# Moving the state sum of a chunked scan from a TensorE identity product to a VectorE addition

**Profiler page.** The page is one execution under the profiler, slowest core; times in us unless marked ns, Lnnn a source line. Parts: engine busy times, 40 slices in busy tenths (PEclk is TensorE's granted clock), DMA queues, the critical chain, the costliest instruction groups (busy, mean ns, idle before and its releaser), DMA issues.

```text
span 756.2 us, 10367 instructions; the slowest of 8 cores (742.7 to 756.2 us)
## 1 busy us (share of the span) xinstructions
PE 609.0 (81%) x3062; PEld 280.8 (37%) x3062; DVE 396.5 (52%) x407; ACT 350.5 (46%) x416; POOL 184.7 (24%) x244
## 2 busy tenths in 40 slices
PE   1669899739468868998799989994887887887885
PEld 1434344314123323443344434442443443433432
DVE  3578866514035444452333332356787687777761
ACT  3749875604144444654133200005556656656752
POOL 3796012365651301000000000004223223224210
PEclk9998999959779989999999999996999999999998
DMA  8937989896599999422899985749799898999801
GB/s 226 281 84 120 164 146 162 169 266 237 200 181 188 200 169 184 120 85 92 190 267 311 255 167 143 164 112 239 200 154 208 196 187 172 191 167 195 196 29 55
DMA packets 126196, 133.69 MB, mean 177 GB/s; under 512 B 82688, under 2 KB 91136, under 8 KB 125632
## 3 DMA queue, kind: packets, MB, share of 16 engines
q1 hardware_dynamic: 107936, 88.64, 48.9%
q0 software_dynamic: 18208, 44.39, 32.9%
HBM read 94.02 MB, written 45.61 MB: 185 GB/s over the span
## 4 chain that ended last, share of the span: by engine, by line
PE 30%; issue 21%; POOL 15%; ACT 11%; DMA 11%; DVE 4%; SPq 3%; DVEq 2%; ACTq 0%; POOLq 0%
PE PA L835 16%; POOL xsd L601 5%; ACT SQJ L1079 4%; PE PZ L748 4%; POOL WE L582 4%; ACT GGN L1095 4%; DMA XR<-x 4%; PE PA L731 3%; DMA WT<-wx 3%; POOL RMS L678 2%; DVE GG L1333 2%; ACT YB L1067 2%; DMA XTT<-xsd 2%; SPq L442 2%; DVEq L1332 2%
## 5 line engine op out<-in xcount | busy, mean ns | idle before, releaser
L1128 DVE SCALAR_TENSOR_TENSOR ACC<-XB,CF,ACC 128x1024 f32<-128x1024 bf16 x108 | 138.8, 1286 | 141.5 <-ACT ACC L979 132.3
L731 PE MATMUL PA<-XN,WT 128*128 128x512 bf16 x576 | 139.4, 396 | 16.0 <-DMA WT<-wx 13.3
L748 PE MATMUL PZ<-WZ,XN 128*128 128x512 bf16 x512 | 121.7, 391 | 37.1 <-DMA WZ<-wz 17.0
L835 PE MATMUL PA<-WE,XTT 128*128 x624 | 138.9, 385 | 6.5 <-issue 4.1
L920 PE MATMUL PZ<-WOUT,GTT 128*128 128x512 bf16 x512 | 115.9, 385 | 0.4 <-ACT GTT L1074 0.4
L1288 DVE CAST YST<-PA 128x1024 bf16<-128x1024 f32 x39 | 47.8, 1225 | 96.0 <-PE PA L835 92.4
L835 PEld LDWEIGHTS PA<-WE,XTT 128*128 128x128 bf16 x624 | 61.7, 99 | 83.4 <-issue 13.5
L731 PEld LDWEIGHTS PA<-XN,WT 128*128 128x128 bf16 x576 | 57.1, 101 | 90.3 <-issue 31.4
L748 PEld LDWEIGHTS PZ<-WZ,XN 128*128 128x128 bf16 x512 | 50.5, 100 | 104.2 <-issue 49.5
L996 ACT ACTIVATE ZST<-PZ 128x512 bf16<-128x512 f32 x64 | 36.8, 598 | 86.2 <-DMA szd<-ZST 40.1
L1067 ACT CAST YB<-PA 128x1024 bf16<-128x1024 f32 x32 | 32.1, 1003 | 92.3 <-PE PA L891 92.3
(11 more groups left out here) (129 smaller groups left out, 632.8 us busy)
## 6 DMA issues: line engine op xcount, KB each, us to landing
WE<-we POOLq DMA_DIRECT2D x64, 256.0 KB, 20.0
ysd<-YST SPq DMA_DIRECT2D x39, 256.0 KB, 3.6
XR<-x SPq DMA_DIRECT2D x16, 512.0 KB, 17.4
sxd<-SXF SPq DMA_DIRECT2D x32, 256.0 KB
szd<-ZST SPq DMA_DIRECT2D x64, 128.0 KB
WOS<-wo SPq DMA_DIRECT2D x16, 512.0 KB, 5.4
SZ<-szd SPq DMA_DIRECT2D x16, 512.0 KB
XC<-x SPq DMA_DIRECT2D x16, 512.0 KB, 4.7
```

The source lines that it names most:

```text
L731: li = e.matmul(PA[:, (n % 2) * 1024 + j * 512: (n % 2) * 1024 + (j + 1) * 512], WT[b][:, k * 128:(k + 1) * 128], XN[:, k * L + half * D + ...
L748: li = e.matmul(PZ[:, (u % 2) * 512:(u % 2 + 1) * 512], XN[:, k * L + c * 128:k * L + (c + 1) * 128], WZ[blk % 2][:, k * 512:(k + 1) * 512 ...
L835: li = e.matmul(PA[:, (s % 2) * 1024 + j * 512: (s % 2) * 1024 + (j + 1) * 512], XTT[s % 3][:, k * 128:(k + 1) * 128], WE[k][:, bass.ds(fi ...
L1128: li = e.scalar_tensor_tensor(ACC[b][:], XB[b][:, 4 - t:1028 - t], CF[:, C_CW + ft * 4 + t:C_CW + ft * 4 + t + 1], ACC[b][:], ALU.mult, AL ...
```

**Timings so far.**

- median of 3 runs: 757.74 us (754.67 to 758.12)
- the profiled execution's own time: 757.76 us
- its span, first to last instruction of the slowest core: 756.2 us
- TensorE products busy: 609.0 us (81%)
- VectorE busy: 396.5 us (52%)
- ScalarE busy: 350.5 us (46%)
- GpSimd busy: 184.7 us (24%)
- the scan in this execution: from about 510 us to the end

**Reference program.**

```python
def scan_fn(state, inp):
    dt_t, x_t, B_t, C_t = inp
    decay = jnp.exp(A[None, :] * dt_t)
    state = state * decay[:, :, None, None]
    state = state + (x_t * dt_t[:, :, None])[..., None] * B_t[:, None, None, :]
    y_t = jnp.einsum('bhpn,bn->bhp', state, C_t)
    return (state, y_t)
...
y = y + x_part * jnp.repeat(D, HEADDIM)[None, None, :]
g = y * jax.nn.silu(z)
g = g * jax.lax.rsqrt(jnp.mean(g ** 2, axis=-1, keepdims=True) + EPS) * norm_w
return jnp.einsum('bld,df->blf', g, out_proj_w)
```

**Patch.** In `p_half` the two products with the identity are gone, and the contribution alone is left in PSUM. VectorE adds S to it and writes the sum as fp32 to a new buffer TS (`state_sum`, where `state_new` stood). `state_new` now reads TS, multiplies by the decay and writes S; it stands behind the gating, ahead of `decay_x` of the next chunk. TensorE waits for the sum (`p_sum`) before it reuses the PSUM room, and for `s_new` before `y_half` reads S.

```diff
+        TS = rooms("TS", 1, DI, F32)[0]
...
                 if 2 * c + h > 0:
-                    e.wait_ge(s_new, 2 * c + h)
-                for j in range(2):
-                    if c > 0:
-                        o_ = h * 1024 + j * 512
-                        e.matmul(PA[:, j * 512:(j + 1) * 512], ident,
-                                 S[c % 2][:, o_:o_ + 512],
-                                 start=True, stop=False)
+                    e.wait_ge(p_sum, 2 * c + h)
                 for j in range(2):
                     o_ = h * 1024 + j * 512
                     li = e.matmul(PA[:, j * 512:(j + 1) * 512],
                                   BTM[:, c * 128:(c + 1) * 128],
                                   DTX[c % 2][:, o_:o_ + 512],
-                                  start=(c == 0), stop=True)
+                                  start=True, stop=True)
                 li.then_inc(p_mm, 1)
...
             def y_half(c, h):
                 if c == NCH - 1:
                     e.wait_ge(dtx, c + 1)
-                    e.wait_ge(s_new, 2 * c)
                 if c == 0 and h == 0:
                     e.wait_ge(g_ev, 4)
+                if c > 0:
+                    e.wait_ge(s_new, 2 * (c - 1) + h + 1)
...
-            def state_new(c, h):
+            def state_sum(c, h):
                 e.wait_ge(p_mm, 2 * c + h + 1)
                 sl = slice(h * 1024, (h + 1) * 1024)
+                if c == 0:
+                    e.tensor_copy(TS[:, sl], PA[:, 0:1024]).then_inc(p_sum, 1)
+                else:
+                    e.tensor_tensor(TS[:, sl], S[c % 2][:, sl],
+                                    PA[:, 0:1024], ALU.add
+                                    ).then_inc(p_sum, 1)
+
+            def state_new(c, h):
+                sl = slice(h * 1024, (h + 1) * 1024)
+                if c >= 2:
+                    e.wait_ge(y_mm, 2 * (c - 1) + h + 1)
                 e.tensor_tensor(v3(S[(c + 1) % 2][:, sl], 32),
-                                v3(PA[:, 0:1024], 32),
+                                v3(TS[:, sl], 32),
                                 mid(WST[:, c * NH:(c + 1) * NH], 32, NH),
                                 ALU.mult).then_inc(s_new, 1)
...
             for c in range(NCH + 1):
                 if c < NCH - 1:
-                    state_new(c, 0)
+                    state_sum(c, 0)
                 if c < NCH:
                     decay_y(c, 0)
                 if c < NCH - 1:
-                    state_new(c, 1)
+                    state_sum(c, 1)
                 if c < NCH:
                     decay_y(c, 1)
                     gating(c)
+                if c < NCH - 1:
+                    state_new(c, 0)
+                    state_new(c, 1)
                 if c + 1 < NCH:
                     decay_x(c + 1)
                     skip_x(c + 1)
```

More of the change, by code:

```diff
@@ L190, in build_nc @@
         s_new = sem("s_new")
+        p_sum = sem("p_sum")
         t1 = sem("t1")
```

**After the run.** The edit cost 1.0% of the run time.

The changed kernel takes 764.54 us (median of 20 runs, 761.99 to 790.98) where the kernel before takes 759.01 us in the same runs. The ratio is 1.0102, with a 95% interval of 1.0073 to 1.0130. It is slower by 1%, some 7.7 us. Ratios here leave out executions in which one die ran at a lower clock for reasons outside the kernel; the medians hold them, and as the kernel before had more, they stand only 5.5 us apart.

The account below looks back on a forecast made before the run. A new loop through VectorE was to bound the chunk: 10.1 us, the sum 1.22, 2.98 less 0.43, hand-overs 0.2, making 14.1 to 14.3 us. Over 14 chunks 1 to 4 us lost: 761 us, range 755 to 769.

Parts of the forecast that it names:

- the loop that the forecast counted on: New loop through VectorE's passes, the state sum and TensorE's second half: 14.1 to 14.3 us a chunk.
- a fall of the clock that it named: On TensorE: longer waits may let its clock fall; no size given.
- The gain from the identity products: One pair, 0.43 us, leaves the loop between output copies; ScalarE's 0.25 us idle limits the gain, to about 13.8 us.
- the old loop: Output copy to output copy through TensorE, ScalarE, VectorE's norm work and the transposes: 14.02 us, could shrink to about 13.8.
- The loop through VectorE's order: VectorE's run from second decay to state sum, the sum, then TensorE to the next decay: 14.1 to 14.3 us.
- the way back through TensorE: From the start of TensorE's second half to the next decay: 2.98 us less 0.43, with some 0.2 for hand-overs.
- The first term: VectorE's unbroken run from second output decay, 7.83 us, plus two more passes 1.14 us apart: 10.1 us.
- the forecast's case of a gain: Sum reaches TensorE with less delay, so 13.8 us rules: 14 chunks gain 3 us, about 754.5 us; not slower.

Follow-up runs that it names:

- GpSimd's delay alone taken away: Changed kernel with the VectorE pass that adds the results moved ahead of skip_x (next chunk's inputs): 760.23 us, ratio 1.0027 to the kernel before.

**Why the prediction was right, and what it missed.**

**The main cause.** The change makes the scan's chunk 0.36 us longer at full clock, 14.38 us for 14.02, because two more VectorE passes behind the gating push the two passes that prepare the next chunk onto GpSimd's two small norm steps. The second of these then takes 1.33 us for 0.57, on the loop from one output copy to the next, by way of the norm. That is 0.76 us lost, against 0.34 us that the missing identity products give (13.68 us when they alone are left out) and some 0.06 that the first of GpSimd's steps gets back (1.23 us for 1.30). With two VectorE passes reordered, so that GpSimd's step takes 0.57 us again and the first state sum comes earlier, the same work ran in 13.62 us a chunk and 749.25 us, 1.4% faster than the kernel before; on the norm's loop only the stretch from GpSimd's second step to the scaling differed, 0.72 us for 1.48. The rest of the loss is TensorE's clock, below.

**The direction, and that the loss is small, were right.** The forecast was 761 us, within 755 to 769; the result was 764.5. The two kernels were also timed side by side, and there the loss was 1.0%, some 7.7 us, where the forecast had 3. The side was partly luck. The chances were 0.44 for slower by over 0.5% and 0.43 for a smaller difference; and with GpSimd's delay alone taken away, so that the loop that the forecast counted on ruled, the ratio was 1.0027 (1.0000 to 1.0054), less than 0.5%. What carried the loss to 1% was a delay that the forecast didn't have, and a fall of the clock that it named but gave no price.

**The gain from the identity products was sized nearly right.** From ScalarE's idle 0.25 us before its copy, the forecast took that much off the old loop, the one through the norm, down to about 13.8 us; with the products alone left out the chunk measured 13.68.

**The loop through VectorE's order was sized right, but it wasn't the one that ruled.** For the chain in which TensorE's second half must await the new state sum, the forecast added 10.1 us from the second output decay to the state sum, the sum, and the way back through TensorE, to 14.1 to 14.3 us. The first term measured 10.10. With GpSimd's delay taken away alone, this loop set the chunk, at 14.17 us, and TensorE waited visibly for the sum. In the changed kernel it hid behind a longer loop: moving the first state sum 2.3 us ahead, and nothing else, left the chunk at 14.38 us.

**The step that failed is that the old loop could shrink.** The forecast moved passes about in VectorE's order and kept every other duration of the old loop, about 13.8 us in all, as it was. But GpSimd's second step took 0.57 us beside the pass that adds the results, which has an operand in PSUM, and as long with VectorE idle in the last chunk, and 1.33 us beside a pass that prepares the next chunk, with both operands in SBUF. The first step shows it in the kernel before already, 0.22 us where VectorE is idle and 1.30 beside a pass of 1.28 us with its operands in SBUF. So the old loop grew to 14.38 us instead of shrinking. For the same reason the forecast's case of a gain, that an earlier sum would leave the old loop of 13.8 us to rule, failed: with the sum 2.3 us earlier the ratio was still 1.0084. The Trainium skill ("SBUF — State Buffer", section "Who interferes with whom") says that a VectorE instruction with two SBUF inputs contends with a GpSimd instruction that reads SBUF, and one with at most one SBUF input, outside the two-port modes, does not. The traces agree, with the durations just given.

**The clock was named, and not sized.** The forecast said only that longer waits on TensorE may let its clock fall. Chunks with a fallen clock rose from 2.6 to 5.1 of 13 (mean of the 8 cores). In the changed kernel such a chunk took 1.2 us more than one at full clock, in the kernel before 1.5, so twice as many didn't cost twice as much. With eight extra products in TensorE's wait for the normed chunk, none is left in either kernel, and the 13 intervals differ by 4.9 us instead of 6.7. So of the 6.7 us that they lost, about 4.9 are the longer chunk, and the rest, not quite 2, is the clock.

**What stays open** is what decides in which chunk the clock falls. TensorE's wait for the normed chunk doesn't tell it by its length: 5.1 slow chunks of 13 in the changed kernel (2.25 us), 2.6 before (2.2), and only 0.4 with the identity products left out (2.6 to 2.7). The changed kernel has another wait, 0.99 us for the next chunk's inputs, but with both passes reordered a wait of 0.98 us is there too, beside one of 1.50, and no chunk was slow. Over the six kernels without extra products the count goes with the length of the chunk: none at 13.62 us, 0.4 at 13.68, 2.6 at 14.02, 3.5 at 14.17, 4.6 and 5.1 at 14.38. Why is not shown; the length alone is not it, since with the extra products there were none at 14.02 and 14.38.

**What to carry to other kernels.**

When passes are added to one engine's order, ask not only how long they take but what they push the later passes onto: a tiny step of another engine on the critical loop can double because of the neighbour it gets. Where a removal of one wait brings little, a second loop may lie right behind it; move both before judging the idea, since here two moves that gave 0.2 us and nothing alone gave 0.76 us a chunk together. And an idle time of TensorE can have a price of its own at its lower clock, here some 2 of 6.7 us, which the sum of durations at full clock leaves out.

**What the runs showed of the hardware.**

A GpSimd step on one column of 128 fp32 values took 0.57 us with VectorE idle or beside a VectorE pass of 1.22 us with one operand in PSUM, and 1.33 us beside one of 1.22 us with both operands in SBUF. Added products can make a kernel faster: eight of them for each chunk, with no use for the result, took the changed kernel from a ratio of 1.0102 to 0.9994, since TensorE's clock no longer fell (granted clock 1.00 for 0.97 and 0.91 in two stretches of 50 us). Fewer products need not bring the clock down: the kernel before with its identity products left out does as many products a chunk as the changed kernel, and had 0.4 slow chunks of 13 at 13.68 us a chunk where the changed kernel had 5.1 at 14.38.
